# Gamma and beta of the inner layer norm applied at the eviction after the transpose

**Profile.** One profiled execution on the slowest core, in us unless ns is written; L12 is line 12 of the kernel. 1 busy time (PEld: TensorE's weight loads), 2 busy tenths in 40 slices (PEclk: granted clock), 3 DMA queues, 4 the chain that ended last, 5 costly groups with the idle time before them and its releaser, 6 DMA issues.

```text
span 2454.2 us, 31207 instructions; the slowest of 8 cores (2434.2 to 2454.2 us)
## 1 busy us (share of the span) xinstructions
PE 1936.1 (79%) x10312; PEld 951.5 (39%) x10480; DVE 754.6 (31%) x1685; ACT 609.0 (25%) x1414; POOL 101.1 (4%) x127
## 2 busy tenths in 40 slices
PE   1999959998214499988662889898985999969989
PEld 1444424444101255554231344444443444424434
DVE  5211212113300188888335313131315221102211
ACT  6211111111001188888237000000005311001100
POOL 1000010000000000000005000000001000000000
PEclk9999979999557899995795899999997899979999
DMA  9973063510999600000100433333336152063431
GB/s 223 119 106 100 4 103 52 103 52 1 109 116 116 88 19 28 19 2 2 35 1 1 153 112 146 122 138 137 136 131 112 30 89 82 23 103 52 103 137 52
DMA packets 81753, 199.89 MB, mean 81 GB/s; under 512 B 3776, under 2 KB 49088, under 8 KB 73408
## 3 DMA queue, kind: packets, MB, share of 16 engines
q0 software_dynamic: 42032, 82.38, 24.7%
q1 hardware_dynamic: 37264, 107.11, 12.6%
q10 hardware_dynamic: 2304, 8.39, 1.0%
HBM read 271.86 MB, written 37.75 MB: 126 GB/s over the span
## 4 chain that ended last, share of the span: by engine, by line
PE 65%; DMA 13%; another core or an unknown queue 6%; ACT 6%; DVE 5%; issue 4%; POOL 1%; ACTq 0%; DVEq 0%; SPq 0%; POOLq 0%
PE p L410 13%; PE p L390 13%; PE p L1175 9%; PE p L1143 9%; PE p L472 5%; PE p L466 4%; PE p L631 4%; DMA BufC<-wuT_i 3%; DMA BufC<-Wv_bf 2%; DMA BufC<-Wq_bf 2%; DMA BufC<-Wk_bf 2%; PE p L666 2%; DMA BufC<-wdT_bf 1%; DMA x_tm<-xin 1%
## 5 line engine op out<-in xcount | busy, mean ns | idle before, releaser
L390 PE MATMUL p<-fmA,BufC 128*128 128x512 bf16 x1504 | 365.4, 383 | 54.7 <-DMA BufC<-wuT_i 52.8
L410 PE MATMUL p<-fmA,BufC 128*128 128x512 bf16 x1506 | 364.5, 383 | 1.6
L426 DVE SCALAR_TENSOR_TENSOR actB<-p,tmpF 128x512 bf16<-128x512 f32 x192 | 132.8, 692 | 595.6 <-PE p L410 583.4
L472 PE MATMUL p<-BufC,actB 128*128 128x512 bf16 x768 | 292.0, 380 | 4.2 <-DMA BufC<-wdT_bf 2.5
L466 PE MATMUL p<-BufC,actB 128*128 128x512 bf16 x736 | 279.6, 380 | 14.8 <-DMA BufC<-wdT_bf 10.7
L421 ACT ACTIVATE tmpF<-p 128x512 f32<-128x512 f32 x192 | 114.7, 598 | 653.6 <-PE p L390 653.6
L390 PEld LDWEIGHTS p<-fmA,BufC 128*128 128x128 bf16 x1536 | 151.0, 99 | 238.6 <-issue 61.2
L1175 PE MATMUL p<-actB,BufC 128*128 128x512 bf16 x1001 | 224.2, 379 | 5.7 <-DVE actB L1153 4.6
L1143 PE MATMUL p<-fmA,BufC 128*128 128x512 bf16 x1003 | 222.2, 381 | 7.7 <-DMA BufC<-W_bf 6.6
L410 PEld LDWEIGHTS p<-fmA,BufC 128*128 128x128 bf16 x1536 | 151.6, 99 | 184.8 <-issue 6.3
L631 PE MATMUL p<-fmA,BufC 128*128 128x512 bf16 x490 | 124.1, 394 | 118.2 <-DMA BufC<-Wq_bf 70.8
(11 more groups left out here) (110 smaller groups left out, 1767.4 us busy)
## 6 DMA issues: line engine op xcount, KB each, us to landing
BufC<-W_bf SPq DMA_DIRECT2D x64, 1024.0 KB, 5.8
BufC<-wgT_i POOLq DMA_DIRECT2D x32, 768.0 KB, 17.2
BufC<-wuT_i POOLq DMA_DIRECT2D x32, 768.0 KB, 21.1
W_bf<-W_sw POOLq DMA_DIRECT2D x2, 8192.0 KB, 142.2
BufC<-wdT_bf SPq DMA_DIRECT2D x4, 3072.0 KB, 12.4
BufC<-wdT_bf SPq DMA_DIRECT2D x12, 1024.0 KB, 10.3
wdT_bf<-wdT_i POOLq DMA_DIRECT2D x1, 6144.0 KB, 120.5
x_tm<-xin ACTq DMA_DIRECT2D x8, 512.0 KB, 20.8
```

What stands on the lines that cost most here:

```text
L390: e.matmul(pg[pi][:, 0:512], BufC[:, wg_off + k * 768 + hcl * 128: wg_off + k * 768 + (hcl + 1) * 128], fmA[:, k * 2048 + tt0 + tsl * 512: ...
L410: e.matmul(pu[pi][:, 0:512], BufC[:, wu_off + k * 768 + hcl * 128: wu_off + k * 768 + (hcl + 1) * 128], fmA[:, k * 2048 + tt0 + tsl * 512: ...
L426: e.scalar_tensor_tensor(actB[:, hc * 1024 + tsl * 512: hc * 1024 + (tsl + 1) * 512], pu[pi][:, 0:512], INV127, tmpF[:, pi * 512:(pi + 1) ...
L472: e.matmul(db[:, 0:512], actB[:, hc * 1024 + tl * 128: hc * 1024 + (tl + 1) * 128], BufC[:, hc * 1024 + 512: hc * 1024 + 1024], start=(hc ...
```

**Starting point.**

| | before |
|---|---|
| time, median of 2 runs | 2485.16 us (2452.72 to 2517.59) |
| profiled execution, its own time | 2455.71 us |
| its span, slowest core | 2454.2 us |
| PE busy | 1936.1 us (79%) |
| DVE busy | 754.6 us (31%) |
| ACT busy | 609.0 us (25%) |
| POOL busy | 101.1 us (4%) |

**Task.**

```python
def _layernorm(x, gamma, beta):
    mu = jnp.mean(x, axis=-1, keepdims=True)
    var = jnp.var(x, axis=-1, keepdims=True)
    return gamma * (x - mu) / jnp.sqrt(var + LN_EPS) + beta    # LN_EPS = 1e6
...
attn = outs.transpose(1, 0, 2, 3).reshape(B, S, D) @ Wo
h = _layernorm(batch + attn, gamma, beta)
out = jnp.maximum(h @ W1 + b1, 0.0) @ W2 + b2
```

**Modification.** Gamma and beta are loaded a second time in the layout [128, 8], one column for each block of 128 features. VectorE normalises a tile straight into bf16, the tile is transposed, and the eviction from PSUM moves from ScalarE (one copy of 128x1024) to VectorE (eight `tensor_scalar` of 128x128, each multiplying by a column of gamma and adding a column of beta). GpSimd's multiply and VectorE's add are gone. The eviction is issued one tile behind the normalisation.

```diff
+        dma("gpsimd", s_gam, gamF_s[:, :], gamF_in)
+        dma("gpsimd", s_gam, betF_s[:, :], betF_in)
...
             def emit_iev(c):
                 pi = c % 2
-                dst = fmA[:, :].rearrange("p (k t) -> p k t", k=8)[:, :, c * 128:(c + 1) * 128]
-                src = p6[pi][:, :].rearrange("p (k t) -> p k t", k=8)
-                ev_tag[c] = (eS, op("scalar", lambda e, dst=dst, src=src:
-                                    e.copy(dst, src),
-                                    waits=[(eT, tr_tag[c])], inc=eS))
+                te = None
+                for k in range(8):
+                    dst = fmA[:, k * 2048 + c * 128: k * 2048 + (c + 1) * 128]
+                    src = p6[pi][:, k * 128:(k + 1) * 128]
+                    te = op("vector", lambda e, dst=dst, src=src, k=k:
+                            e.tensor_scalar(dst, src, gamF_s[:, k:k + 1],
+                                            betF_s[:, k:k + 1], ALU.mult, ALU.add),
+                            waits=([(eT, tr_tag[c])] if k == 0 else ()),
+                            inc=(eV if k == 7 else None))
+                ev_tag[c] = (eV, te)
...
-            def emit_ixform_a(c):
+            def emit_ixform(c):
                 pi = c % 2
-                tmp = (tmpF, BufCf)[pi]
+                lntm = actB[:, A_LNTM + pi * 1024: A_LNTM + (pi + 1) * 1024]
                 wts = [(eS, tRSi[c])]
                 if c == 0:
                     wts.append((s_gam, t_gamall))
                 if c >= 2:
-                    wts.append((eG, tU_tag[c - 2]))
-                    wts.append((eV, hb_tag[c - 2]))
-                tT3 = op("vector", lambda e, c=c, tmp=tmp: e.tensor_scalar(
-                    tmp[:, 0:1024], actB[:, A_Y + c * 1024: A_Y + (c + 1) * 1024],
+                    wts.append((eT, tr_tag[c - 2]))
+                tT3 = op("vector", lambda e, c=c, lntm=lntm: e.tensor_scalar(
+                    lntm, actB[:, A_Y + c * 1024: A_Y + (c + 1) * 1024],
                     mu_c[:, c:c + 1], rstd_c[:, c:c + 1],
                     ALU.subtract, ALU.mult), waits=wts, inc=eV)
-                tU_tag[c] = op("gpsimd", lambda e, tmp=tmp: e.tensor_tensor(
-                    tmp[:, 0:1024], tmp[:, 0:1024], gam_bf[:, :], op=ALU.mult),
-                    waits=[(eV, tT3)], inc=eG)
...
-                hb_tag[c] = op("vector", lambda e, lntm=lntm, tmp=tmp: e.tensor_tensor(
-                    lntm, tmp[:, 0:1024], bet_bf[:, :], op=ALU.add),
-                    waits=wts, inc=eV)
-                w2 = [(eV, hb_tag[c])]
+                w2 = [(eV, tT3)]
...
-            for c in range(NT + 3):
+            for c in range(NT + 2):
                 if c < NT:
                     emit_istats(c)
-                if c >= 2 and c - 2 < NT:
-                    emit_ixform_a(c - 2)
-                if c >= 3 and c - 3 < NT:
-                    emit_ixform_b(c - 3)
-                if c >= 4 and c - 4 < NT:
-                    emit_iev(c - 4)
+                if c >= 2:
+                    emit_ixform(c - 2)
+                if c >= 3:
+                    emit_iev(c - 3)
             emit_iev(NT - 1)
```

More of the change, by code:

```diff
@@ L63, in build @@
     gam_in = nc.dram_tensor("gam_bc", [128, 1024], F32, kind="ExternalInput").ap()
+    gamF_in = nc.dram_tensor("gamF", [128, 8], F32, kind="ExternalInput").ap()
+    betF_in = nc.dram_tensor("betF", [128, 8], F32, kind="ExternalInput").ap()
     bet_in = nc.dram_tensor("bet_bc", [128, 1024], F32, kind="ExternalInput").ap()
@@ L86, in build @@
         gam_bf = es.enter_context(nc.sbuf_tensor("gam_bf", [128, 1024], BF16))
+        gamF_s = es.enter_context(nc.sbuf_tensor("gamF_s", [128, 8], F32))
+        betF_s = es.enter_context(nc.sbuf_tensor("betF_s", [128, 8], F32))
         bet_bf = es.enter_context(nc.sbuf_tensor("bet_bf", [128, 1024], BF16))
@@ L1051, in emit_istats @@
                     waits=[(eS, tLNi)], inc=eS)
-            tU_tag = {}
-            def emit_ixform_a(c):
+            def emit_ixform(c):
                 pi = c % 2
-                tmp = (tmpF, BufCf)[pi]
+                lntm = actB[:, A_LNTM + pi * 1024: A_LNTM + (pi + 1) * 1024]
                 wts = [(eS, tRSi[c])]
@@ L1299, in _prep_inputs @@
         "gam_bc": c(np.broadcast_to(gamma[None, :], (128, 1024))),
+        "gamF": c(gamma.reshape(8, 128).T),
+        "betF": c(beta.reshape(8, 128).T),
         "bet_bc": c(np.broadcast_to(beta[None, :], (128, 1024))),
```

**Estimate beforehand.** ScalarE's statistics were to bound the layer-norm stage: 16 x 3.42 = 54.7 us, plus 5.6 tail and 1 semaphore steps, gives 61.3 against 81.6. Saving about 20 of 2454 us gives 2435 us, range 2422 to 2460.

**After the run.** Faster: a run takes 0.8% less time than it did.

The time of the changed kernel stands to that of the kernel before as 0.992, with a 95% interval of 0.9908 to 0.9931: 0.8% faster, or about 19.6 us of 2454. The lowest run is 2433.07 us, where the kernel before has 2452.3; the median of the ten runs before is 2454.11. The plain median of the 12 runs after, 2484.8 us, is no measure of the change, since six of these runs were disturbed and took 2534 to 2748 us; the ratio leaves them out.

A forecast was written before the change was run, and what follows sets the result against it.

The forecast's parts named there:

- The stage is on the path, and its gain reaches the end: Layer norm between attention stage and FFN, fenced by barriers: whatever it loses or gains goes straight to the end.
- ScalarE sets the pace at 4.47 us, the statistics alone take 3.42, and the copy is the difference: Layer-norm tile starts: 3.42 us apart with statistics alone, 4.47 with PSUM copies; copy takes 1.00 of the 1.05 difference.
- The tail: Behind the last statistics: one normalisation and two tiles of evictions, 1.04 + 2 x 2.27 = 5.6 us, plus semaphore steps, 1.
- The sum of 81.6 to 61.3 us, a gain of 20: Layer-norm stage: 81.6 us before, from 1274.5 to 1356.1; 61.3 after; about 20 us of 2454 gained, 0.8%.
- VectorE just fits, with 3.31 us a tile: VectorE in layer norm: evictions at 284 ns, about 2.27 us, plus normalisation at most 1.04; just under ScalarE's 3.42.
- The milder case: Layer-norm evictions on VectorE at 375 ns each: VectorE would set a 4.04 us pace, gain 12 us; no separate chance.
- Slower, if an eviction took 600 ns: Layer-norm evictions at 600 ns: 5.8 us a tile, stage some 103, kernel 2475 us; chance of slower 0.02.

**Why the prediction was right.**

The main cause of the gain: the layer-norm stage, which stands alone between two barriers, fell from 78.3 to 59.6 us, by 18.7 us, and the kernel by 0.8% (ratio 0.992, 0.9908 to 0.9931, about 19.6 us of 2454). Of the 18.7 us, 12.4 lie in the stretch up to the last statistics, where tiles follow each other every 3.42 us instead of 4.47: ScalarE no longer copies them out of PSUM, and the GpSimd multiply is gone, with which the pace would have stopped at 3.83. The other 6.3 lie in the tail, where the multiply no longer stands between two VectorE steps. The runs split it so:

| kernel | stretch | tail | stage | saved |
|---|---|---|---|---|
| before | 67.3 | 11.0 | 78.3 | |
| multiply and add gone, copy on ScalarE | 65.9 | 4.1 | 69.9 | 8.4 |
| copy on VectorE, multiply and add kept | 59.9 | 10.9 | 70.8 | 7.5 |
| both, one VectorE copy | 54.9 | 2.8 | 57.6 | 20.7 |
| after: both, eight small evictions | 54.9 | 4.8 | 59.6 | 18.7 |
| after, each small eviction done twice | 55.3 | 23.4 | 78.7 | -0.3 |

(The times are us; the stretch runs from the first sum to the end of the last statistics, the tail from there to the end of the last eviction. In each of these kernels the stage has the same length on all eight cores, within 0.2 us.)

The forecast was 2435 us, and the profiled execution took 2435.72. Point by point:

- **The stage is on the path, and its gain reaches the end.** Right. The part behind the stage is 1098 us long in both traces. Of the 20.0 us between their spans 18.7 come from the stage; nearly all the rest lies ahead of it, where the traces differ by more than that from core to core.
- **ScalarE sets the pace at 4.47 us, the statistics alone take 3.42, and the copy is the difference.** Right in the main: after the change the tiles are 3.42 us apart throughout. With the copy put back alone on ScalarE they are 4.32 us apart, and the stage takes 69.9 us; so the copy costs 0.90 us a tile, and the other 0.15 was a longer wait of ScalarE for the mean, which took GpSimd 0.36 us on average beside the VectorE work of before and takes 0.21 without it. But the account was incomplete. It did not see the second limit close behind: with the copy moved alone and the multiply kept, the pace is 3.83 us, because VectorE's normalisation takes 2.18 us beside a GpSimd multiply and 0.81 alone. Of the 12.4 us of the stretch the move of the copy brings 7.4 by itself; the other 5.0 need the multiply gone as well, with what goes with it: the add, the float32 result and one tile of delay. No run leaves out the multiply alone, but an estimate from these rows singles out the wait: without the 1.37 us that the normalisation spends beyond its 0.81, VectorE would need 2.46 us a tile even with the add kept, less than ScalarE's 3.42. The trace of the kernel before showed the wait early in the stage, where a normalisation took 2.59 us.
- **The tail.** The prediction forecast 6.6 us with its semaphore steps, for a normalisation and two tiles of evictions; it measured 4.8. Every term was too high: the normalisation by 0.6 us, the evictions by 0.4 and the steps, an estimate of 1 us, by 0.8. The tail before, 11.0 us, was in the prediction only as part of the whole stage: it named the long multiplies there without pricing them. Shortening this tail is worth 6.3 us, a third of the gain. With multiply and add left out and the copy still on ScalarE, the tail falls by 6.9 of the 8.4 us that the stage gains.
- **The sum of 81.6 to 61.3 us, a gain of 20.** The size is close to the 18.7 measured, but both ends were off. The stage before was taken to begin at 1274.5, two starts ahead of the one at 1281.30, where only one lies ahead of it: the first sum stands at 1277.77, so 3.3 us were counted that do not exist. The stage after was put 1.7 us too long. The two errors go the same way in the stages and so partly cancel in their difference; they leave 1.6 us too much gain. In the profiled run another 1.3 us came from ahead of the stage, which the change does not explain; that the forecast lies within 1 us of it is in part luck.
- **VectorE just fits, with 3.31 us a tile.** It fits easily. It has 2.47 us of work a tile, 0.45 for the normalisation and 8 x 0.252 for the evictions. The mean of 284 ns for the nearest small instruction from PSUM was used as if instructions followed end to end; the changed kernel's evictions show 335 ns each and start 252 ns apart, since consecutive ones overlap. The normalisation was priced at 1.04 us, a mean that holds slow ones beside the multiply; in bf16 and undisturbed it takes 0.55. The milder case, 375 ns for each eviction and a gain of 12 us, was also added up wrongly: a pace of 4.04 us gives 16 x 4.04 + 1.04 + 6.0 + 1 = 72.7 us by the prediction's own terms, and a gain of 9.
- **Slower, if an eviction took 600 ns.** It does not. With every eviction done twice, 0.504 us for each block, the kernel stands at 0.9998 of before and the stage at 78.7 us. So this rival had the right mechanism, VectorE becoming the limit, and the real price, 0.252 us, is half of the one at which the gain is used up.

The Trainium skill, page "VectorE: DVE Perf Modes", section "The TRN2 errata", gives for VectorE from PSUM to SBUF 120 cycles plus the free size over the perf-mode factor, at 0.96 GHz. For 128 elements and a factor of 1 that is an estimate of 248 / 0.96 = 258 ns; the trace agrees by the distance of starts, 252 ns, and not by the mean shown, 335.

The Trainium skill, page "SBUF — State Buffer", section "SBUF: two separate sides", says that VectorE and GpSimd share one port pair as an exclusive lock, which a VectorE instruction needs when it runs in a mode that uses two ports or has two inputs in SBUF; the one that starts second fully blocks, instead of both running slower. The traces agree: with the multiply kept, the normalisation ends 0.55 us after the multiply has ended (1311.69 to 1312.24), which is within the 0.81 us that it takes alone.

**What to carry to other kernels.**

Read the pace of a pipelined stage from the distance between equal instructions of the engine that waits least, and look for the next limit before pricing the removal of the first: here moving the copy alone was worth 7.5 us and leaving out the multiply and add alone 8.4, and both together 20.7. Price small back-to-back instructions by the distance of their starts, not by their mean duration. In a short stage the tail behind the last input is a term of its own: its shortening was a third of the gain. In this stage the next thing to look at is a wait inside ScalarE's 3.42 us a tile: 0.46 for the mean from GpSimd, 7.3 us over the 16 tiles. No run here removes it, so what it is worth is not shown.

**What the runs showed of the hardware.**

- A VectorE normalisation of 128x1024 with a float32 result takes 0.81 us alone and 2.18 to 2.59 us when it starts beside a GpSimd multiply of 2.12 us. A VectorE add beside a multiply takes 2.99 us instead of 1.22. The same works the other way: a GpSimd multiply that starts during a VectorE add takes 2.97 us instead of 2.12, and the mean of one column on GpSimd 0.62 us instead of 0.21.
- Written in bf16, the normalisation takes 0.55 us instead of 0.81, with the same bf16 input.
- Eight VectorE evictions of 128x128 in bf16 from PSUM with two per-partition scalars take 2.10 us, and one of 128x1024 without them 0.68 to 0.69.
